# Attention scores from two float32r parts instead of three bf16 parts, with the second maximum scores moved ahead in TensorE's order and the output normalised by pairs of batches

### What is the reference?

```python
x = _L0_cond_ref(x, ...)                       # gated MLP with a ternary down projection
h = _layernorm(x) * g1[:, None, :] + b1[:, None, :]
q, k, v = jnp.split(h @ W_qkv.T + b_qkv, 3, axis=-1)     # each (32, 16 heads, 128, 8)
scores = jnp.einsum('bhqd,bhkd->bhqk', q, k) / math.sqrt(DH)
attn = jax.nn.softmax(scores, axis=-1)
o = jnp.einsum('bhqk,bhkd->bhqd', attn, v)
o = o.transpose(0, 2, 1, 3).reshape(B, P, H)
x = x + (o @ W_o.T + b_o) * a1[:, None, :]
...                                            # layer norm, tanh-gelu MLP, residual
```

### Which lines change?

The stacks become float32r (4 bytes). q and k are cut into two parts each, and three products (high with high, high with low, low with high) are stacked, so that each feature has four rows, a head contracts over 32 rows (one quarter of the array), and the four quarters times four slots hold the 16 heads. Both parts are made by GpSimd; the casts of VectorE are gone. The maxima are cut into two parts (two GpSimd operations for four). TensorE issues the second maximum scores before the weighted sum of b's first half and the transposition of the maxima. The weighted sums of two batches share the bank, and the turning, the reciprocal of the sums, the scaling and the turning back are done once for two batches on twice the columns.

```diff
-Q_PART = [0, 0, 0, 1, 1, 2]
-K_PART = [0, 1, 2, 0, 1, 0]
-HROWS = 64
-SLOTS = NH // 2
+Q_PART = [0, 0, 1]
+K_PART = [0, 1, 0]
+ROWS = 32
+STEP = 4
+MAX_ROW = 3
+SLOTS = 4
...
-        q_part, k_part = sb("q_part", [D, 3, GT], BF16), sb("k_part", [D, 3, GT], BF16)
-        q_st = [sb(f"q_st{n}", [P, SLOTS, GT], BF16) for n in range(STACKS)]
+        q_part, k_part = sb("q_part", [D, 2, GT], F32R), sb("k_part", [D, 2, GT], F32R)
+        q_st = [sb(f"q_st{n}", [P, SLOTS, GT], F32R) for n in range(STACKS)]
...
             def scores(kind, c, r, w_st, m_st):
-                for j in range(4):
-                    for f in range(2):
-                        rows = slice(f * HROWS, (f + 1) * HROWS)
-                        last = mm(bank(pair[f])[:, j * P:(j + 1) * P], w_st[c // GRP % STACKS][rows, 4 * r + j, t0:t0 + P],
-                                  m_st[c // GRP % STACKS][rows, 4 * r + j, t0:t0 + P])
+                for u in range(SLOTS):
+                    for e in range(2):
+                        f = r + 2 * e
+                        rows = slice(f * ROWS, (f + 1) * ROWS)
+                        last = mm(bank(pair[e])[:, u * P:(u + 1) * P], w_st[c // GRP % STACKS][rows, u, t0:t0 + P],
+                                  m_st[c // GRP % STACKS][rows, u, t0:t0 + P])
...
             def weigh(b, r):
...
-                    pe.wait_ge(b_turn, b) if b else pe.wait_ge(a_h0T, B)
+                    if b == 0:
+                        pe.wait_ge(a_h0T, B)
+                    elif b % 2 == 0:
+                        pe.wait_ge(b_turn, b // 2)
...
+                if pre:
+                    max_scores(b + LEAD, 1)
                 if on:
                     weigh(b, 0)
                 if 0 <= b + LEAD - 1 < B:
                     transpose_max(b + LEAD - 1)
-                if pre:
-                    max_scores(b + LEAD, 1)
...
-            def cast_q(g):
-                v.tensor_copy(q_part[:, 0, :], q_f[:, :]).then_inc(q_cast, 1)
-            def cast_k(g):
-                v.tensor_copy(k_part[:, 0, :], k_f[:, :]).then_inc(k_cast, 1)
...
             def attention(b):       # VectorE
-                if 0 <= b - 1 < B:
-                    normalize(b - 1)
+                if b >= 2 and b % 2 == 0:
+                    turn_pair(b // 2 - 1)
+                if b >= 3 and b % 2 or b == B:
+                    invert_sums((b - 2) // 2)
                 if 0 <= b + LEAD < B:
                     maxima(b + LEAD, 0)
-                if 0 <= b - 1 < B:
-                    turn_back(b - 1)
-                g = (b + 8) // GRP
-                if b >= 0 and b % GRP == 0 and g < NG:
-                    cast_q(g)
-                if b >= 0 and b % GRP == 1 and g < NG:
-                    cast_k(g)
...
                 if 0 <= b + LEAD < B:
                     maxima(b + LEAD, 1)
+                if b >= 3 and b % 2 or b == B:
+                    turn_back((b - 2) // 2)
...
+            def q_high(g):          # GpSimd
+                p.tensor_tensor(q_part[:, 0, :], q_f[:, :], zero_c[:, :].to_broadcast([P, GT]), ALU.add).then_inc(q_step, 1)
+            def q_low(g):
+                p.tensor_tensor(q_part[:, 1, :], q_f[:, :], q_part[:, 0, :].bitcast(F32), ALU.subtract).then_inc(q_step, 1)
```

More of the change, by code:

```diff
@@ L9 @@
 BF16 = mybir.dt.bfloat16
+F32R = mybir.dt.float32r
 I16 = mybir.dt.int16
@@ L42 @@
 AV_BANK, MISC_BANK, X_BANK = 0, 7, 0
-BF16_ONES = float(np.array([0x3f803f80], dtype=np.uint32).view(np.float32)[0])
 ROUND = 1.5 * 2.0 ** 23
@@ L49 @@
 B_AT = B + LEAD
-CONST_DONE = 32
+CONST_DONE = 16
 FIRST = dict(eye=P, t2=D, scale_fside=B, b_t1=1, b_t2=1)
@@ L174, in build @@
         b_ov = sb("b_ov", [D, 1])
-        zero_b = sb("zero_b", [HROWS, GT], BF16)
+        zero_b = sb("zero_b", [ROWS, GT])
         scale0 = sb("scale0", [D, B])
@@ L215, in build @@
         q_f, k_f = sb("q_f", [D, GT]), sb("k_f", [D, GT])
-        q_rest, k_rest = sb("q_rest", [D, GT]), sb("k_rest", [D, GT])
-        q_part, k_part = sb("q_part", [D, 3, GT], BF16), sb("k_part", [D, 3, GT], BF16)
-        q_st = [sb(f"q_st{n}", [P, SLOTS, GT], BF16) for n in range(STACKS)]
-        k_st = [sb(f"k_st{n}", [P, SLOTS, GT], BF16) for n in range(STACKS)]
+        q_part, k_part = sb("q_part", [D, 2, GT], F32R), sb("k_part", [D, 2, GT], F32R)
+        q_st = [sb(f"q_st{n}", [P, SLOTS, GT], F32R) for n in range(STACKS)]
+        k_st = [sb(f"k_st{n}", [P, SLOTS, GT], F32R) for n in range(STACKS)]
         v_pad = sb("v_pad", [P, 2, GRP, NH // 4, VPITCH])
         mx = sb("mx", [P, 2, 2, 2, 4])
-        m_rest = sb("m_rest", [P, NH])
-        m_part = sb("m_part", [P, 2, 2, 4, SLOTS], BF16)
-        m_T = sb("m_T", [HROWS, 2, P], BF16)
+        m_part = sb("m_part", [P, 2, 4, 2, SLOTS], F32R)
+        m_T = sb("m_T", [ROWS, 2, P])
         probs = sb("probs", [P, 3, 2, 4, P])
-        o_turn = sb("o_turn", [P, NH // 2, 32])
-        rinv = sb("rinv", [P, NH // 2, 2])
-        o_norm = sb("o_norm", [P, NH // 2, 2, DH])
+        o_turn = sb("o_turn", [P, NH, 32])
+        rinv = sb("rinv", [P, NH, 2])
+        o_norm = sb("o_norm", [P, NH, 2, DH])
         projT = sb("projT", [D, GRP, P])
@@ L279, in q_done @@
         def q_done(g):
-            return 16 * 7 * (g // STACKS + 1) + (CONST_DONE if g % STACKS else 0)
+            return 16 * 4 * (g // STACKS + 1) + (CONST_DONE if g % STACKS else 0)
         def k_done(g):
-            return 16 * 6 * (g // STACKS + 1) + (CONST_DONE if g % STACKS else 0)
+            return 16 * 3 * (g // STACKS + 1) + (CONST_DONE if g % STACKS else 0)
         @block.sync
@@ L294, in stack_q @@
                 for r in rows:
-                    sp.dma_start(q_st[g % STACKS][r:P:DH, :, :], q_part[:, Q_PART[r], :]).then_inc(q_stacked[g % STACKS], 16)
+                    sp.dma_start(q_st[g % STACKS][r:P:STEP, :, :].bitcast(F32),
+                                 q_part[:, Q_PART[r], :].bitcast(F32)).then_inc(q_stacked[g % STACKS], 16)
             def stack_k(g, rows):
                 for r in rows:
-                    sp.dma_start(k_st[g % STACKS][r:P:DH, :, :], k_part[:, K_PART[r], :]).then_inc(k_stacked[g % STACKS], 16)
+                    sp.dma_start(k_st[g % STACKS][r:P:STEP, :, :].bitcast(F32),
+                                 k_part[:, K_PART[r], :].bitcast(F32)).then_inc(k_stacked[g % STACKS], 16)
             def clear_max(g):
-                sp.dma_start(q_st[g % STACKS][6:P:2 * DH, :, :], zero_b[:, :]).then_inc(q_stacked[g % STACKS], 16)
+                sp.dma_start(q_st[g % STACKS][MAX_ROW:P:ROWS // 2, :, :].bitcast(F32), zero_b[:, :]).then_inc(q_stacked[g % STACKS], 16)
             def first_q(g):
-                sp.wait_ge(q_cast, g + 1)
                 if g >= STACKS:
@@ L308, in first_q, with second_k @@
                 clear_max(g)
-                stack_q(g, [0, 1, 2])
+                sp.wait_ge(q_step, 2 * g + 1)
+                stack_q(g, [0, 1])
             def second_q_first_k(g):
[L312 to L325, removed]
+                sp.wait_ge(q_step, 2 * g + 2)
+                stack_q(g, [2])
+                sp.wait_ge(k_step, 2 * g + 1)
+                stack_k(g, [0, 2])
+            def second_k(g):
+                sp.wait_ge(k_step, 2 * g + 2)
+                stack_k(g, [1])
             sp.wait_ge(stack_const_set, 2)
-            sp.wait_ge(const_set, 6)
+            sp.wait_ge(const_set, 5)
             for n in range(1, STACKS):
-                for r in (6, 7):
-                    sp.dma_start(k_st[n][r:P:DH, :, :], k_st[0][r:P:DH, :, :]).then_inc(k_stacked[n], 16)
-                    sp.dma_start(q_st[n][r:P:DH, :, :], q_st[0][r:P:DH, :, :]).then_inc(q_stacked[n], 16)
+                for st, done in ((k_st, k_stacked), (q_st, q_stacked)):
+                    sp.dma_start(st[n][MAX_ROW:P:STEP, :, :].bitcast(F32), st[0][MAX_ROW:P:STEP, :, :].bitcast(F32)).then_inc(done[n], 16)
             for n in range(1, STACKS):
@@ L338, in _ @@
                 second_q_first_k(g)
-                third_q_second_k(g)
-                third_k(g)
+                second_k(g)
             for b in range(1 - LEAD, B):
@@ L355, in _ @@
                     if stage == 2:
-                        third_q_second_k(g)
-                    if stage == 3:
-                        third_k(g)
+                        second_k(g)
             for g in range(NG):
@@ L413, in weigh @@
                         rows = slice(VW * j, VW * (j + 1))
-                        last = mm(bank(AV_BANK)[rows, r * P:(r + 1) * P], v_pad[:, g % 2, s, j, WINDOW[i]:WINDOW[i] + VW],
+                        last = mm(bank(AV_BANK)[rows, at:at + P], v_pad[:, g % 2, s, j, WINDOW[i]:WINDOW[i] + VW],
                                   probs[:, (2 * b + r) % 3, f, j, :], i == 0, f == 1, True)
@@ L429, in transpose_max @@
             def transpose_max(c):
-                pe.wait_ge(b_m, 4 * c + 4)
+                pe.wait_ge(b_m, 2 * c + 2)
                 shared_free("m", c)
```

(93 more changed lines are left out.)

43 lines of the change are left out of this document (8 added, 35 removed).

### What does the profiler show before the change?

How to read it: one execution, slowest core, us unless ns; L and a number is a source line. 1 busy time by engine, 2 the same in 40 slices (tenths; PEclk the granted TensorE clock), 3 DMA queues, 4 the chain that set the end, 5 groups by cost and what they waited for, 6 DMA issues and landing times.

```text
span 330.9 us, 8183 instructions
## 1 busy us (share of the span) xinstructions
PE 281.8 (85%) x2892; PEld 155.0 (47%) x2892; DVE 253.5 (77%) x657; ACT 183.4 (55%) x291; POOL 182.9 (55%) x364
## 2 busy tenths in 40 slices
PE   2879999899988687878787878799668999999994
PEld 1444444454444345454545454556435454454441
DVE  5479999898899948887878787888875667666542
ACT  3355677687767456767676767667444233333330
POOL 7241876996994848484848585753254432223300
PEclk9999999999999859999999999999996999999998
DMA  7940000330330004343344434340000000111112
GB/s 241 312 88 1 3 1 3 103 95 2 100 100 2 4 4 114 96 126 85 95 116 111 103 90 120 81 129 9 4 8 2 0 10 22 34 33 32 32 32 63
DMA packets 26216, 21.55 MB, mean 65 GB/s; under 512 B 4385, under 2 KB 25537, under 8 KB 25921
## 3 DMA queue, kind: packets, MB, share of 16 engines
q1 hardware_dynamic: 25600, 20.11, 22.9%
q10 hardware_dynamic: 576, 0.94, 0.9%
HBM read 4.26 MB, written 2.10 MB: 19 GB/s over the span
## 4 chain that ended last, share of the span: by engine, by line
PE 44%; DVE 26%; POOL 12%; issue 12%; ACT 5%; POOLq 0%; DVEq 0%
PE psum L274 37%; DVE mx L886 11%; DVE hid L832 3%; POOL q_rest L1009 2%; POOL q_part L1011 2%; PE psum L432 2%; ACT q_f L678 1%; ACT v_pad L673 1%; POOL xn_tile L1070 1%; PE psum L458 1%; DVE projT L905 1%; PE psum L621 1%; POOL m_rest L1035 1%; PE psum L533 1%; PE psum L466 1%
## 5 line engine op out<-in xcount | busy, mean ns | idle before, releaser
L886 DVE TENSOR_REDUCE mx<-psum 128x8 f32<-128x1024 f32 x64 | 76.1, 1191 | 21.7 <-PE psum L274 21.7
L717 ACT ACTIVATE probs<-psum 128x1024 f32<-128x1024 f32 x64 | 65.3, 1023 | 30.2 <-PE psum L274 29.9
L274 PE MATMUL psum<-w_early,h0T 128*128 128x512 f32 x128 | 69.4, 627 | 0.0
L750 ACT ACTIVATE g_act<-psum,w_late 128x512 f32<-128x512 f32 x32 | 22.0, 687 | 45.5 <-PE psum L274 45.5
L274 PE MATMUL psum<-probs,v_pad 128*32 128x128 f32 x1024 | 42.9, 288 | 1.6 <-DVE o_turn L893 1.2
L274 PE MATMUL psum<-q_st,k_st 64*128 64x128 bf16 x512 | 26.2, 224 | 10.3 <-DVE mx L886 9.9
L274 PEld LDWEIGHTS psum<-probs,v_pad 128*32 128x32 f32 x1024 | 25.6, 112 | 18.5 <-issue 10.8
L274 PE MATMUL psum<-h2T,w_late 128*128 128x512 f32 x64 | 31.3, 605 | 0.0
L274 PE MATMUL psum<-g_act,w_late 128*128 128x512 f32 x64 | 28.8, 592 | 0.0
L700 ACT ACTIVATE hrnd<-hid,qscale 128x512 f32<-128x512 f32 x32 | 23.0, 720 | 8.6 <-DVE qscale L858 8.0
L694 ACT ACTIVATE gate<-psum,rstd 128x512 f32<-128x512 f32 x32 | 22.0, 687 | 9.6 <-PE psum L274 9.0
(11 more groups left out here) (125 smaller groups left out, 548.3 us busy)
## 6 DMA issues: line engine op xcount, KB each, us to landing
q_st<-q_part SPq DMA_DIRECT2D x48, 128.0 KB
k_st<-k_part SPq DMA_DIRECT2D x48, 128.0 KB, 2.4
x_tok<-x SPq DMA_DIRECT2D x8, 256.0 KB, 8.8
out<-out_t SPq DMA_DIRECT2D x8, 256.0 KB, 2.3
w_late<-late SPq DMA_DIRECT2D x1, 1159.5 KB, 9.6
w_early<-early ACTq DMA_DIRECT2D x3, 256.0 KB, 6.1
k_st<-k_st SPq DMA_DIRECT2D x4, 128.0 KB, 5.1
q_st<-q_st SPq DMA_DIRECT2D x4, 128.0 KB
```

The costliest lines, as they stand in the source:

```text
L274: return nc.tensor.matmul(o, w, m, start=start, stop=stop, skip_group_check=shares)
L717: nc.scalar.activation(probs[:, n % 3, :, :, :].rearrange("p f j q -> p (f j q)"), psum[:, pair[0]:pair[1] + 1, :].rearrange("p a b -> p ( ...
L750: nc.scalar.activation(g_act[:, f, :], bank(2 + f % 2), ACT.Gelu_apprx_tanh, bias=wl("b_f1")[:, f:f + 1]).then_inc(c_gelu[f], 1)
L886: v.tensor_reduce(mx[:, c % 2, :, r, :], psum[:, pair[0]:pair[1] + 1, :].rearrange("p f (j k) -> p f j k", j=4), X_AXIS, ALU.max, negate=T ...
```

### What were the times without the change?

| | value |
|---|---|
| time, median of 3 | 336.07 us |
| span of the profiled execution, first to last instruction | 330.9 us |
| mean granted TensorE clock | 0.971 |
| busy over the span: PE, DVE, ACT, POOL | 281.8, 253.5, 183.4, 182.9 us |
| busy in 20 to 107 us (gated MLP): PE, DVE | 80.1, 79.0 of 87 us |
| busy in 125 to 245 us (attention): PE, DVE, ACT, POOL | 97.7, 100.2, 77.2, 74.3 of 120 us |
| granted clock in 107 to 125 us, in 125 to 245 us | 0.72, 1.00 |

### Did it help?

The kernel now needs 23.5% more time.

The changed kernel takes 414.14 us (median of 4 runs, 413.52 to 418.26) against 336.06 us of the kernel before on the same chip: a ratio of 1.235, 95% interval 1.228 to 1.242. The forecast was 320 us. An execution is some 2 us longer than its span here (413.54 and 411.6 us); the profiled execution of the kernel before, with its span of 330.9 us, was so probably a little faster than the timed median.

The account below looks back on a forecast made before the run. VectorE and TensorE with their hand-overs were to bound the attention at 3.75 us per batch, 0.54 less for some 29 batches (16 us); with perhaps 1 us from the gated stage, 319 us, stated as 320, range 311 to 338.

Parts of the forecast that it names:

- VectorE bounds the attention together with the hand-overs from TensorE: Attention before the change: VectorE busy 100.2 of 120 us, its idle time ended almost only by TensorE, 17.0 us ahead of maxima.
- VectorE needs 3.0 us per batch in place of 3.6: VectorE in attention, per batch: turnings save 0.16 us, k cast 0.28, q cast and half the reciprocals perhaps 0.15.
- The new order takes away most of VectorE's waiting of 0.6 us per batch: Attention: second maximum scores issued earlier remove most of VectorE's 0.6 us wait per batch (17.0 us over 28).
- A float32r product is a single pass, eight scores take 0.43 us: TensorE's attention scores: single pass at float32 pace, two quarters side by side, 0.2 us more for each of four groups.
- the 1.72 forecast: TensorE's four groups of float32r scores per attention batch, each group of eight estimated at about 0.43 us.
- TensorE's own issue of 2.6 us becomes 3.4: TensorE per attention batch: four scores, two weighted sums, projections and a transposition, about 2.6 us, rising to 3.4 with float32r.
- The period becomes 3.75 us: Attention time per batch, set by both engines and hand-overs: near 3.75 us, 0.54 less for some 29 batches, 16 us.
- The stated way to end slower: Attention scores: float32r costs two float32 passes, eight take 0.97 us, TensorE 5.6 per batch, about 373 us; slower had 0.24.

### Why was the prediction wrong?

The main cause of the measured outcome is TensorE's clock: in the changed kernel it falls to its lower level at 107.9 us and stays there through the whole attention until 336.6 us, though TensorE is busy for 120.00 of 120 us in 165 to 285 us. The same kernel with 16 extra products inserted once at 139 us, which lift the clock at 143 us, took 340.4 us in place of 414.1, and with 32 at 137 us 342.3 us in one execution. So some 74 of the 78 us lost hang on the clock from there on. The batches say the same: at the lower clock one takes 6.8 us on average (50 maxima, two per batch, in 170 us) in place of 4.29, which makes about 73 us over 29 batches.

- *VectorE bounds the attention together with the hand-overs from TensorE.* Right for the kernel before, where a batch took 4.29 us. With the new order and the pairs alone, in bf16, the kernel took 318.4 us against 337.0, a batch about 3.5 us (34 maxima in 145 to 205 us), and VectorE was busy 36.0 of 40 us.
- *VectorE needs 3.0 us per batch in place of 3.6.* Right: the turnings cost 359 and 218 ns per batch (forecast 357 and 218), the casts are gone, and in the run with 32 extra products VectorE was busy for 74.6 us over 49 maxima, 3.04 us per batch.
- *The new order takes away most of VectorE's waiting of 0.6 us per batch.* Half of it: in 145 to 205 us VectorE was idle ahead of the maxima for 10.2 us over 29 of them in the kernel before, and for 6.3 us over 34 with the new order and the pairs in bf16.
- *A float32r product is a single pass, eight scores take 0.43 us.* The kind was right: eight float32r scores of the program stand as eight matmuls in the timeline, where eight float32 products of a weighted sum stand as sixteen. The 0.43 comes from no row, for half of the 0.97 us of eight float32 loads is 0.49. At the clock of 1.00 eight scores took 0.59 us (eight bf16 ones of 64 rows 0.23 to 0.33 from start to start with the order and the pairs alone), but sixteen took 0.61 us where a group on quarters 0 and 2 of the array met one on quarters 1 and 3. The Trainium skill, in "TensorEngine Tiling (Array Packing)", section "Key Properties", says that different tiles can load weights and multiply in parallel; these rows agree. So the four groups of a batch took 1.79 us together, close to the 1.72 forecast: each group was too cheap, and the meeting of two was not counted.
- *TensorE's own issue of 2.6 us becomes 3.4.* Too small even at the clock of 1.00: with the 32 extra products, a batch took 4.21 us on TensorE with a projection and 3.2 without, 3.96 on average. The term that was mis-sized most is the two weighted sums, 0.4 us of the 0.56. They were put at 0.38 us each, from the row of their weight loads; their products took 0.57 from start to start in the kernel before already:

```profile
183.19 0.65 PE L274 MATMUL psum<-probs,v_pad 128*32 128x128 f32 x16
183.76 0.40 PE L274 MATMUL psum<-k_st,q_st 64*128 64x128 bf16 x8
```

- *The period becomes 3.75 us.* At the clock of 1.00, after the 32 extra products, 49 maxima passed in 100 us, about 4.1 us per batch, and TensorE alone bounded it, busy for 99.4 of these 100 us. Against the 4.29 us before, float32r leaves about 0.2 us of the 0.8 that the other half of the change gains per batch. So with the clock of before the gain would have been some 6 us in place of 16, an estimate from 0.2 us over 29 batches.
- *The clock.* This is the step that failed, and it was not in the prediction at all: TensorE's issue of 3.4 us per batch was worked out for the granted clock of 1.00 that the kernel before had in 125 to 245 us. The clock of that kernel too had fallen to 0.50 at the changeover, from 113.8 to 124.0 us, and the profile showed it as 0.72 for 107 to 125 us. The question was not asked whether the changed work would bring the clock back as the old did. It does not. At the lower clock TensorE needs 7.51 us for a batch with a projection (202.60 to 210.11 us) and 5.32 without (210.11 to 215.43), 6.8 on average, where 3.4 had been forecast.
- *The stated way to end slower*, two float32 passes and 373 us, named the right engine but the wrong mechanism.

Why float32r does not bring the clock back is shown only in part. With the same shapes, counts and order in bf16 (two parts, less accurate) the kernel took 310.6 us, in one execution, and its clock was back at 124 us, after the same sequence of projection, eight scores and weighted sum that the changed kernel goes through from 118 us; the scores took 0.53 us there against 1.04. So products of 32 rows alone do not keep the clock down; with float32r in them, in this order, it stayed down. The order adds to it: with the old order put back, float32r and the pairs kept, the kernel took 364.6 us (358.0 to 364.9), and its clock went up and down four times. Float32r with the old order and without the pairs took 358.7 us in one execution, so the pairs do not matter much for it. Two things come with the old order: a batch with a projection takes 6.8 us at the lower clock in place of 7.5, as scores meet twice on different quarters, and the projection stands next to a weighted sum. Which of these lets the clock rise was not told apart.

What takes the clock down is open as well. Filling TensorE's waits of the last three gated steps with 18 extra products only moved the fall from 107.9 to 120.4 us and left the time at 410.8 us. After a burst at 137 or 139 us, in the steady attention, the clock held. So in the new order the steady float32r attention kept either level once it had it, apart from one dip of 3.4 us in one profile, while its first steps lost the higher one. Whether it is the raised clock itself that keeps it up, or the burst's delay of the other engines against TensorE, was not told apart. The Trainium skill, in "TensorE: Matmul & The Clock Gate", section "Part 1: The HAM clock gate", says that "activity releases the throttle". The burst agrees. The changed kernel does not, if activity is read as the profile's busy time: TensorE was busy for 120.00 of 120 us in 165 to 285 us and stayed at 0.50. Here the measurement decides.

### What carries over to other kernels?

Ask of every change to TensorE's work which clock it will run at, above all behind a stage change where the kernel before already dips: a busy TensorE at 0.50 is a state that a kernel can stay in. To test for it, insert one burst of dense products whose result is overwritten; if the kernel gets faster by computing more, and its profile shows the clock raised from there on, the clock was the cause. Size TensorE's work by its products from start to start, and not by its weight loads, which were a third too short for the weighted sums here. And test the halves of a double change apart, and together: the new order with the pairs gained 5.6% in bf16, float32r with neither lost 6%, and the two together lost 23%.

### What did the runs show of the hardware that was not expected?

- Eight float32r scores of 32 rows by 128 columns, two quarters side by side, take 0.59 us at the clock of 1.00 and 1.04 us at 0.50; sixteen over four quarters take 0.61 and 1.07 us where they come in turn. The same eight in bf16 take 0.53 us at 0.50. So the four float32r quarters ran side by side: a group on the other two cost 0.02 us more. In one place, where the second group began later, sixteen took 1.40 us at 0.50.
- The granted clock stayed at 0.50 for 229 us, and in 165 to 285 us of it the profile shows TensorE busy for 120.00 of 120 us.
- Dense bf16 products raised it, 32 of them 4.8 us after the first (137.09 us; the clock up at 141.9) and 16 of them 3.9 us after it (139.25; 143.1). It then held through the rest of the same float32r attention and on to the end, 198 us, and with the 16 for 116 us to a dip of 3.4 us.
- The two float32r kernels in the old order changed level several times in an execution; four executions of the one with the pairs took 358.0 to 364.9 us.
